# Folding the two passes over V for the first 64 tokens into one product

## The diff under test

For the columns of the first 64 tokens, the two products V_hi·pT_hi and V_lo·pT_hi become one. Its table `V_fold` holds the rounded parts of the first 64 keys in its upper 64 partitions and their rests in the lower 64; the 64 partitions of `pT_hi` that were zero now hold a second copy of the first 64. For the other 256 columns the two products stay, and V_hi·pT_lo stays at 512 columns. ScalarE makes the second copy per item, VectorE fills `V_fold` per V tile with two operations. `V_fold` lies where `a_f` lies, and a scratch output of ScalarE moves from `a_f` to `trash`.

```diff
--- before.py
+++ after.py
@@ -248,6 +248,8 @@
         lb_raw = [sb("lb_raw_0", C, at=at_prep + 12 * C), sb("lb_raw_1", C, at=at_hT_lo + 4 * C)]
         bo_bc = sb("bo_bc", C, at=at_prep + 16 * C)
         la_hl = sb("la_hl", 2 * B * KT * R, F32R, at=at_a_f)
+
+        V_fold = sb("V_fold", HB * 2 * P, F32R, at=at_a_f)
         lb_hi = [sb("lb_hi_0", C, F32R, at=at_probs_1), sb("lb_hi_1", C, F32R, at=at_pT + 4 * B * P)]
         lb_lo = [sb("lb_lo_0", C, F32R, at=at_hT_lo + 4 * (3 * B * P + C)), sb("lb_lo_1", C, F32R, at=at_pT + 4 * (B * P + C))]
         angles = sb("angles", 4 * P, at=at_hT_lo + 4 * (2 * B * P + C))
@@ -302,7 +304,7 @@
         s_piece, s_free, s_swap, s_v_hi, s_qk = sem("s_piece"), sem("s_free"), sem("s_swap"), sem("s_v_hi"), sem("s_qk")
         s_S, s_masked, s_max, s_exp, s_inv, s_probs = (sem("s_S"), sem("s_masked"), sem("s_max"), sem("s_exp"),
                                                        sem("s_inv"), sem("s_probs"))
-        s_PT, s_pT_hi, s_pT_lo = sem("s_PT"), sem("s_pT_hi"), sem("s_pT_lo")
+        s_PT, s_pT_hi, s_pT_lo, s_pT_twin = sem("s_PT"), sem("s_pT_hi"), sem("s_pT_lo"), sem("s_pT_twin")
         s_PV, s_oT_hi, s_oT_lo = sem("s_PV"), sem("s_oT_hi"), sem("s_oT_lo")
         s_Y, s_acc = sem("s_Y"), sem("s_acc")
         s_square, s_quad, s_poly, s_abs = (sem("s_square"), sem("s_quad"), sem("s_poly"), sem("s_abs"))
@@ -660,7 +662,7 @@
                     act.wait_ge(s_abs, r)
                 act.copy(hT_v[0][:, :, r, :], from_.rearrange("p (k t) -> p k t", k=KT)).then_inc(s_h2_hi, 1)
                 if r < HB:
-                    scratch = a_f[:, C:2 * C].rearrange("p (k t) -> p k t", k=KT)
+                    scratch = trash[:].rearrange("p (k t) -> p k t", k=KT)
                 else:
                     scratch = pre_v[:, :, r + 1, :] if r < B - 1 else probs[0][:].rearrange("p (k t) -> p k t", k=KT)
                 act.activation(scratch, h2_of(r), ACT.Abs, accum_out=rs[:, r:r + 1]).then_inc(s_abs, 1)
@@ -721,6 +723,9 @@
                     act.copy(pT_hi[0:H64, 0:P], bank(PT_BANK, 0, P)[0:H64])
                     act.copy(pT_hi[0:H64, P:2 * P], bank(PT_BANK, 0, P)[H64:P])
                     act.copy(pT_hi[:, 2 * P:4 * P], bank(PT_BANK, P, 3 * P)).then_inc(s_pT_hi, 1)
+
+                    act.wait_ge(s_pT_hi, n - 1)
+                    act.copy(pT_hi[H64:P, 0:2 * P], pT_hi[0:H64, 0:2 * P].bitcast(F32)).then_inc(s_pT_twin, 1)
                 for kind, u, j in pieces_at(n - 1):
                     if kind == "V":
 
@@ -1017,8 +1022,6 @@
                 if u == 0:
                     dve.wait_ge(s_b1, 16)
                     dve.wait_ge(s_piece, len(PIECES))
-                if u == 4:
-                    dve.wait_ge(s_abs, HB)
                 if u == 6:
                     dve.wait_ge(s_Y, ITEMS)
                 if u >= 8:
@@ -1119,16 +1122,18 @@
 
                         at = slice(j * 2 * P, (j + 1) * 2 * P)
                         dve.wait_ge(s_v_hi, 4 * u + j + 1)
-                        dve.tensor_tensor(V_lo[:, at], bank(NUMBER[kind, u, j] % RING, 0, 2 * P), V_hi[:, at].bitcast(F32),
-                                          ALU.subtract).then_inc(s_free, 1)
+                        from_ = bank(NUMBER[kind, u, j] % RING, 0, 2 * P)
+                        if u > 0:
+                            dve.wait_ge(s_PV, 8 * (u - 1) + 4 + j + 1)
+                        dve.tensor_copy(V_fold[0:H64, at], V_hi[0:H64, at].bitcast(F32))
+                        dve.tensor_tensor(V_fold[H64:P, at], from_[0:H64], V_hi[0:H64, at].bitcast(F32), ALU.subtract)
+                        dve.tensor_tensor(V_lo[:, at], from_, V_hi[:, at].bitcast(F32), ALU.subtract).then_inc(s_free, 1)
                 for j in CONDS_AT.get(n - 1, ()):
                     cond_lo(j)
                 if n == 0:
 
                     dve.wait_ge(s_cond, 8)
-                    for t in (pT_hi, pT_lo):
-                        ins = dve.memset(t[H64:P, 0:2 * P].bitcast(F32), 0.0)
-                    ins.then_inc(s_zero, 1)
+                    dve.memset(pT_lo[H64:P, 0:2 * P].bitcast(F32), 0.0).then_inc(s_zero, 1)
                 ropes = [p for p in pieces_at(n) if p[0] in "QK"]
                 for p in ropes[:1]:
                     rope(*p)
@@ -1499,8 +1504,11 @@
                 if m > 0:
                     pe.wait_ge(s_oT_lo, m)
                 v = v_at(m % 4, group(m) % 2)
-                pe.matmul(bank(PV_BANK), V_hi[:, v], pT_hi[:], start=True, stop=False)
-                pe.matmul(bank(PV_BANK), V_lo[:, v], pT_hi[:], start=False, stop=False)
+
+                pe.matmul(bank(PV_BANK, 2 * P, 4 * P), V_hi[:, v], pT_hi[:, 2 * P:4 * P], start=True, stop=False)
+                pe.matmul(bank(PV_BANK, 2 * P, 4 * P), V_lo[:, v], pT_hi[:, 2 * P:4 * P], start=False, stop=False)
+                pe.wait_ge(s_pT_twin, m + 1)
+                pe.matmul(bank(PV_BANK, 0, 2 * P), V_fold[:, v], pT_hi[:, 0:2 * P], start=False, stop=False)
                 pe.wait_ge(s_pT_lo, m + 1)
                 pe.matmul(bank(PV_BANK), V_hi[:, v], pT_lo[:], start=False, stop=True).then_inc(s_PV, 1)
```

## The computation

```python
qg = q.reshape(B, G, rep, T, D)
scores = jnp.einsum('bgrtd,bgsd->bgrts', qg, k) * D ** (-0.5)
causal = jnp.tril(jnp.ones((T, T), dtype=bool))
scores = jnp.where(causal, scores, -jnp.inf)
# softmax over the keys s, then the weighted sum of v over s
```

## Baseline

| | before |
|---|---|
| time, median of 3 | 714.99 us |
| profiled execution: its own time / span | 714.92 / 713.0 us |
| PE busy | 704.2 us (99%) |
| PEld, weight loads | 594.1 us (83%) |
| ScalarE busy (ACT) | 458.2 us (64%) |
| VectorE busy (DVE) | 426.2 us (60%) |
| GpSimd busy (POOL) | 474.9 us (67%) |

### Its profile

The page is one execution under the profiler, slowest core; times in us unless marked ns, Lnnn a source line. Parts: engine busy times, 40 slices in busy tenths (PEclk is TensorE's granted clock), DMA queues, the critical chain, the costliest instruction groups (busy, mean ns, idle before and its releaser), DMA issues. The chain is left out here.

```text
span 713.0 us, 12187 instructions
## 1 busy us (share of the span) xinstructions
PE 704.2 (99%) x3675; PEld 594.1 (83%) x3675; DVE 426.2 (60%) x991; ACT 458.2 (64%) x1250; POOL 474.9 (67%) x463
## 2 busy tenths in 40 slices
PE   8999999999999999999999999999999999999998
PEld 6788888888888888888888888888878888787887
DVE  4733655555555555555555567866737765897754
ACT  4656556656666676666566666777766674896553
POOL 4788789668777987796566756867799775730000
PEclk9999999999999999999999999999999999999999
DMA  9625012102221332131111210122133332400101
GB/s 274 167 58 185 0 31 62 58 15 60 75 75 30 88 104 75 34 87 59 31 30 30 61 44 26 51 74 75 30 104 100 110 103 79 142 2 1 59 17 45
DMA packets 52321, 49.08 MB, mean 69 GB/s; under 512 B 4434, under 2 KB 38882, under 8 KB 52258
## 3 DMA queue, kind: packets, MB, share of 16 engines
q1 hardware_dynamic: 50994, 46.39, 21.8%
q10 hardware_dynamic: 752, 1.12, 0.5%
q0 software_dynamic: 512, 0.79, 0.4%
HBM read 45.93 MB, written 2.10 MB: 67 GB/s over the span
## 5 line engine op out<-in xcount | busy, mean ns | idle before, releaser
L748 ACT ACTIVATE probs<-probs,neg_max 128x64 f32<-128x64 f32 (+1 forms) x256 | 93.0, 364 | 135.1 <-DVE neg_max L1115 135.1
L1246 POOL TENSOR_TENSOR W_lo<-raw,W_hi 128x512 fp32r<-128x512 f32 x132 | 170.9, 1315 | 5.1 <-ACT W_hi L580 5.0
L1305 POOL TENSOR_TENSOR probs<-probs,row_inv 128x128 f32<-128x128 f32 (+1 forms) x128 | 62.2, 507 | 127.3 <-DVE row_inv L907 127.3
L1327 PE MATMUL psum<-hT_hi,W_hi 128*128 128x512 f32 x320 | 130.0, 406 | 0.0
L1329 PE MATMUL psum<-hT_hi,W_lo 128*128 128x512 f32 x320 | 125.3, 391 | 0.0
L1328 PE MATMUL psum<-hT_lo,W_hi 128*128 128x512 f32 x320 | 125.1, 391 | 0.0
L1276 POOL TENSOR_TENSOR rot_s<-rot_s,tables 128x512 f32<-128x512 f32 x80 | 103.3, 1292 | 2.6 <-ACT rot_s L622 2.1
L1482 PE MATMUL psum<-W_hi,oT_hi 128*128 128x512 f32 x256 | 100.9, 394 | 0.9 <-ACT oT_hi L705 0.4
L1483 PE MATMUL psum<-W_lo,oT_hi 128*128 128x512 f32 x256 | 100.1, 391 | 0.0
L1080 DVE TENSOR_TENSOR acc<-psum,acc 128x512 f32<-128x512 f32 x64 | 43.9, 686 | 80.4 <-PE psum L1487 80.3
L580 ACT CAST W_hi<-raw 128x512 fp32r<-128x512 f32 x132 | 78.9, 637 | 13.8 <-DMA raw<-in_L_attn_Wq 5.7
(11 more groups left out here) (225 smaller groups left out, 1457.7 us busy)
## 6 DMA issues: line engine op xcount, KB each, us to landing
raw<-in_L_attn_Wq SPq DMA_DIRECT2D x48, 256.0 KB, 2.9
raw<-in_L_attn_Wo SPq DMA_DIRECT2D x48, 256.0 KB, 2.8
raw<-in_L_ffn_w SPq DMA_DIRECT2D x20, 256.0 KB, 2.8
raw<-in_L_attn_Wk SPq DMA_DIRECT2D x12, 256.0 KB, 2.8
raw<-in_L_attn_Wv SPq DMA_DIRECT2D x12, 256.0 KB, 2.9
acc<-in_x SPq DMA_DIRECT2D x4, 512.0 KB, 4.9
out<-acc SPq DMA_DIRECT2D x7, 256.0 KB, 2.0
b_bc<-in_L_ffn_b SPq DMA_DIRECT2D x2, 768.0 KB, 5.7
```

Of the source, the lines that this page charges most:

```text
L748: ins = act.activation(part, part, ACT.Exp, bias=neg_max[:, col:col + 1], accum_out=row_sum[:, col:col + 1])
L1246: pool.tensor_tensor(packed_view(lo, kind), split_view(raw_of(i), kind), packed_view(hi.bitcast(F32), kind), ALU.subtract).then_inc(s_lo, 1)
L1327: pe.matmul(to, s_h, m_h, start=first and i == 0, stop=False)
```

## Forecast, written ahead of the run

The prediction took TensorE to bound the kernel while the attention items run, with the added ScalarE and VectorE work beside it. 714.99 - 6.2 (products) + 0.3 (new waits) = 709.1 us, range 707.8 to 711.3.

## Measured

The edit hardly moved the run time (+0.30%).

The kernel became slower: 716.98 us, the median of 20 runs (715.83 to 720.57), against 715.21 us before, the median of 20 runs taken beside them. The ratio is 1.0030, with a 95% interval from 1.0021 to 1.0038. The profiled execution took 717.02 us and has a span of 715.4 us, 2.4 us more than before.

What follows compares the result with a forecast made beforehand.

Steps and rivals of the forecast that it cites:

- The products: TensorE, attention items: an item's products with V go from 0.68 to 0.584 us, gain 0.097; 64 items give 6.2 us.
- The slack: One middle step: cast ends at 308.07, first product with it starts at 313.28; 5 us take the copy and its semaphore.
- the added 24 us on ScalarE: ScalarE, per item: a 64x256 copy of about 0.37 us, some 24 us in all, lying beside TensorE.
- at most 0.84 us per V tile: VectorE, 32 V tiles: two small operations priced by a 0.42 us subtract; four PSUM banks in turn should hide them.
- 0.3 us of new waits: Last steps, less TensorE work between transposes and values: some tenths of a microsecond of new waits, 0.3 us off the gain.
- TensorE shows gaps only from 600 to 620 us: Attention part before the change: TensorE bounds the kernel; gaps only from 600 to 620 us, 0.45 us of them.
- strongest opposing case: Each item: twin late, TensorE stands still about 0.37 us; 17.5 us more, 732.5 us. Slower by over 0.2%: 0.04.

## Looking back

### Why the prediction was wrong

Attention is done in 64 items, one per batch element and key group. The change takes products off TensorE and adds two things beside it: ScalarE's second copy of the first 64 keys' probabilities, once per item ("the copy"), and VectorE's two operations per V tile on the combined table ("the table", 32 tiles). The kernel took 716.98 us where 709.1 was forecast and 715.21 was measured before.

**The products: right.** The forecast was that three products of 256 columns at 0.119 us and one of 512 at 0.227 us replace three at 0.227, 0.097 us per item and 6.2 us in all. The starts of items move ahead by 0.09 us each, and with the products alone the kernel took 709.74 us, 5.4 us less than before and within 0.7 us of the 709.1 forecast for everything.

**The slack: this step failed.** The forecast took one step in the middle, where ScalarE's rounded probabilities were ready 5 us ahead, and concluded that the added 24 us on ScalarE and at most 0.84 us per V tile on VectorE lie beside TensorE throughout, with 0.3 us of new waits. TensorE indeed never waited for the copy: even in the tightest item it ended 1.2 us ahead of the product that reads it. But the forecast asked only when the added result is needed, not what else stands behind the added instruction on its engine. In the traces each engine works through its instructions in the order of the program (ScalarE's rounded output at 520.40 us, shown below, stands behind a weight cast at 519.87), so what was delayed is everything behind the copy and behind the table work: the rounded output that TensorE's output product reads, the accumulation that frees its PSUM bank, the polynomial of the next stage. The slack of those is not 5 us everywhere. From the end of ScalarE's rounded output (oT_hi) to the start of the product that reads it there were, in the kernel before, 3.3 us in that middle step, 2.4 us at item 49, 0.48 at item 50, 0.06 at item 51, 0.36 at item 56 and 0.52 at item 57. The forecast also said that TensorE shows gaps only from 600 to 620 us, but in the kernel before it has 0.72 us of them from 525 to 600 as well. One of them, with the instruction that it waits for:

```profile
532.51 0.58 ACT L705 CAST oT_hi<-psum 128x512 fp32r<-128x512 f32 x1
```

```profile
533.15 0.51 PE L1482 MATMUL psum<-W_hi,oT_hi 128*128 128x512 f32 x1 [0.37 <-ACT oT_hi L705]
```

So the tight items could be read from the trace of before. A size was off as well: for the at most 0.84 us per V tile, the table's two operations took 1.0, 1.2 and 1.6 us at three of the last eight tiles. The side work took 7.2 us (716.98 against 709.74) where 0.3 had been put.

**The main cause: VectorE's table work on the last eight V tiles.** With table and without, both without the copy, the kernels took 714.09 and 709.74 us, so the table costs 4.35 us. From item 0 to item 63 it costs 3.3 us in the traces, and with it left out only for the last 8 of 32 tiles the same stretch is 3.3 us shorter, so those eight account for all of the 3.3. The rest of the 4.35 lies outside that stretch and in the spread of the runs (the two profiled executions are 3.35 us apart). The chain, as the traces show it, is this one. VectorE's timeline in the kernel after, at two neighbouring tiles:

```profile
492.48 0.62 DVE L1128 CAST V_fold<-V_hi 64x256 fp32r<-64x256 f32 x1
493.12 0.42 DVE L1129 TENSOR_TENSOR V_fold<-psum,V_hi 64x256 fp32r<-64x256 f32 x1
...
501.54 0.79 DVE L1128 CAST V_fold<-V_hi 64x256 fp32r<-64x256 f32 x1
502.34 0.42 DVE L1129 TENSOR_TENSOR V_fold<-psum,V_hi 64x256 fp32r<-64x256 f32 x1
```

That is 1.0 and 1.2 us ahead of the rotary products and of the reciprocal of the row sums. The reciprocal starts at 505.75 us, and at 503.46 where the table work on the last eight tiles is left out, with TensorE only 0.3 us apart. GpSimd's normalisation waits for that reciprocal, and its weight splits stand behind it; they free the buffers for the next weight transfers, ScalarE waits for those transfers, and its rounded output stands behind them. GpSimd's normalisation, first in the kernel after, then in the kernel with the new products alone, without table and copy:

```profile
506.00 0.97 POOL L1310 TENSOR_TENSOR probs<-probs,row_inv 128x128 f32<-128x128 f32 x2 [3.83 <-DVE row_inv L912]
```

```profile
503.32 0.97 POOL L1307 TENSOR_TENSOR probs<-probs,row_inv 128x128 f32<-128x128 f32 x2 [3.22 <-DVE row_inv L910]
```

These are 2.7 us apart where TensorE in the two kernels is only 0.7 us apart (item 50 at 504.65 and 503.95). The end of the chain, ScalarE and then TensorE in the kernel after:

```profile
519.87 0.62 ACT L582 CAST W_hi<-raw 128x512 fp32r<-128x512 f32 x1 [0.66 <-DMA raw<-in_L_ffn_w]
520.40 0.58 ACT L707 CAST oT_hi<-psum 128x512 fp32r<-128x512 f32 x1
```

```profile
521.03 0.50 PE L1487 MATMUL psum<-W_hi,oT_hi 128*128 128x512 f32 x1 [1.74 <-ACT oT_hi L707]
```

With the products alone that rounded output starts at 517.26 and TensorE keeps its lead. At items 56 to 58 TensorE waits again, 0.9 us for the rounded output and 1.7 us for VectorE's accumulation, which there stands behind 1.6 us of table work. The single links of the chain were not tried one by one. With the whole table work moved behind the rotary products, where it still stands ahead of the reciprocal, and with its second operation reading SBUF in place of PSUM, the kernel took 715.50 us, 1.5 less than the 716.98 of the change as made: moving it gave part of the cost back, and how much of that is the place and how much the other form stays open.

**The second cause: the copy in the last two items.** The forecast's strongest opposing case was that TensorE waits for the copy at each item, 732.5 us; that did not happen. Without any copy the kernel took 714.09 us, and without the copies of items 62 and 63 alone 713.88, so 62 of 64 copies are free and two cost 3 us. There, VectorE's wait for ScalarE's terms of a polynomial is 0.6 us longer with the copy (0.4 us). VectorE's instruction on them then starts just behind a GpSimd instruction in place of just ahead, and takes 1.54 us in place of 0.71. The accumulation behind them comes 1.4 us later than in the kernel before, and in the next step the rest of the probabilities comes late by as much again.

**The sum by medians.** From 715.16 us, the products take 5.42 off, the table gives 4.35 back and the copy 2.89: 716.98 us. These are differences along one order of steps, so they add up by themselves; the copy without the table was not measured. Item 0 also started 0.56 us later in the profiled execution after; with the same table and copy and the old products it was 0.30 later, and with less of them 0.14 earlier to 0.36 later, and it is the smallest of the parts.

**A rival that is partly true.** One could say that the chains beside TensorE were already as long as its own work and would eat any gain. With the products alone TensorE still waits 0.5 us for ScalarE's rounded output and 1.0 us for VectorE's accumulation, where it waited 0.4 us for each before. That is 0.7 us more, about the 0.8 us by which the gain fell short (5.4 of 6.2), and it is small beside the 7.2 us of the side work.

### What to carry to other kernels

When work moves from a full engine to one that is only 60% busy, look for the step with the least slack and not for a typical one, and look at every result that stands behind the new instruction in its engine's order. Here a 99% busy TensorE with waits of 0.4 us in single steps was a sign that other chains were as long there. Test the two halves of such a change by themselves: here the halves are -5.4 and +6.5 us, and the whole, +1.8 us, tells of neither.

### What the runs showed of the hardware that was not expected

**The table's copy between SBUF and SBUF stretched beside GpSimd, the subtraction that reads PSUM did not.** The same 64x256 copy from SBUF took from 0.274 to 1.669 us in 32 executions, the subtraction behind it from 0.417 to 0.419, though in 6 of the 32 GpSimd was running when it started. The forecast had priced both by a PSUM row, 0.42 us. The instructions of a source line in the kernel after (duration min/median/max in ns):

```profile
L1128 DVE CAST V_fold<-V_hi x32: 274/346/1669, 59.3 to 576.1; 64x256 fp32r<-64x256 f32 x32
```

```profile
L1129 DVE TENSOR_TENSOR V_fold<-psum,V_hi x32: 417/418/419, 60.2 to 577.3; 64x256 fp32r<-64x256 f32 x32
```

The copy of 1.17 us at 576.15 ended at 577.32, and GpSimd's weight splits, which began at 574.63, ended at 577.17. So it is in all 16 executions that took over 0.3 us: each began while a GpSimd instruction was running and ended 0.14 to 0.15 us behind that instruction's end, as if it had been held until then. Of the 16 short ones, 13 began with GpSimd idle and 3 in the last 0.06 us of its instruction. What counted for this copy was whether a GpSimd instruction had already started, so a delay of some tenths could cost it up to the length of that instruction. What a VectorE instruction that starts first does to GpSimd's was not looked at. The Trainium skill, "GPSIMD Engine Reference", section "8. Key points", says that GpSimd shares its SBUF interfaces with VectorE and that they contend in VectorE's two-port mode and where it has two SBUF inputs. For two SBUF inputs the trace agrees: a 128x512 operation of the polynomial took 0.68 us alone and 1.54 us at 612.29, beside GpSimd. The table's copy has one SBUF input, and in which mode it ran no trace shows; it took 0.27 us alone and 1.17 us and more beside GpSimd.

**Behind short pauses of TensorE its clock fell.** In the kernel without the last eight tiles' table work TensorE paused 1.63 us before 612.72 and 1.53 us before 617.61, and then the starts of its 512-column products came 0.43 us apart from 619.54 to 621.25, where 0.227 us is usual. That is the lower of the two levels, 1.2 GHz, and the granted clock of the stretch from 620 to 625 us was 0.74. It cost 1.6 us: from the products behind the second pause to the next item's output product the trace has 4.44 us, where the kernel after has 2.85 at full clock. The Trainium skill, "TensorE: Matmul & The Clock Gate", section "What's actually happening", gives the same two levels, 1.2 and 2.4 GHz; the halved pace here agrees. Once it fell behind a single pause: with the table work behind the rotary products, the clock fell 0.8 us after the pause of 1.77 us that ended at 577.40. It does not fall in each execution: the kernel after has such pauses too, and its 14 runs with a mean clock of 1.000 took 715.83 to 717.45 us, its 6 runs at 0.998 or less 717.96 to 720.57. The kernel before has no pause over 0.4 us in its attention part, and none of its 38 runs beside the experiments had a mean clock below 0.999. So in some runs the pauses went with a loss beyond their own length. That they bring the fall was seen in the traces and not tried by itself.
